# Target attention over 200 items: values as the stationary operand of the cross products, spread weights moving

## The edit

The roles of the two operands of the cross products are swapped: the values of two items (128 x 128) are the stationary operand, and their spread weights (128 x 32) move. The 25 items of a tile are taken as 12 pairs and a single one. The product has 128 partitions (two items x 64 numbers) and 32 columns (two items x 16 targets); a bank of PSUM holds those of four tiles. Two copies by ScalarE take the two diagonal blocks of 64 x 16 to the upper and lower 64 partitions of `mixed`, and the projection, with W_value's transpose twice above one another (128 x 64), adds them up. There are no picks. The softmax sums are spread likewise by GpSimd, one matmul per round makes them a column of 128, and its reciprocal scales the output in the last copy. VectorE's help in the last round is gone.

```diff
-    LATE = (3, 5, 7)
-    J = 5
-    GROUPS = LI // J
+    J = 2
+    GROUPS = (LI + J - 1) // J
     JM, JD = J * TB, J * D
     SQ = 32
     SCALE = float(D) ** -0.5
     MASKED = 100000000.0
 
-    assert LI % J == 0 and JM <= P and JD <= 512 and ROUNDS * RT * TB == B
+    assert JD == P and ST * JM <= 512 and ROUNDS * RT * TB == B
...
-        spread = sb("spread", [P, 2, ST, LI, TB])
-        recip = sb("recip", [JM, 2, ST])
-        crossed = sb("crossed", [JM, 2, JD])
-        mixed = sb("mixed", [D, P])
+        spread = sb("spread", [P, HALVES, HT, LI, TB])
+        sum_spread = sb("sum_spread", [P, RT, TB])
+        recip = sb("recip", [P, 1])
+        mixed = sb("mixed", [P, RT, TB])
...
-                        sp.wait_ge(cross_ready, RT * (r - 1) + HT * (j + 1))
+                        sp.wait_ge(cross_ready, HALVES * (r - 1) + j + 1)
...
-            sp.dma_start(wv_sb[:, :], w_value).then_inc(wv_in, 16)
+            for x in range(J):
+                sp.dma_start(wv_sb[:, x, :], w_value).then_inc(wv_in, 16)
...
 
             def body(r, first, left):
                 for k in range(2):
-                    for h in range(2):
+                    for h in range(HT):
+                        j = HT * k + h
                         pool.wait_ge(exps_ready, RT * r + ST * k + HT * (h + 1))
                         if not first:
-                            pool.wait_ge(cross_ready, RT * (r - 1) + ST * k + HT * (h + 1))
-                        t0 = HT * h
-                        n = 1 if not left and ST * k + t0 + 1 in LATE else HT
-                        w = weights[:, k, t0:t0 + n, :].rearrange("p t i -> p (t i)")
+                            pool.wait_ge(cross_ready, HALVES * (r - 1) + j + 1)
+                        w = weights[:, k, HT * h:HT * (h + 1), :]
                         nc.gpsimd.tensor_tensor(
-                            spread[:, k, t0:t0 + n, :, :].rearrange("p t i m -> p (t i) m"),
-                            w.unsqueeze(2).to_broadcast([P, n * LI, TB]),
-                            own[:, :].unsqueeze(1).to_broadcast([P, n * LI, TB]),
+                            spread[:, j, :, :, :],
+                            w.unsqueeze(3).to_broadcast([P, HT, LI, TB]),
+                            own[:, :].unsqueeze(1).unsqueeze(1).to_broadcast([P, HT, LI, TB]),
                             ALU.mult).then_inc(spread_ready, 1)
+                    if not first:
+                        pool.wait_ge(denom_ready, r)
+                    nc.gpsimd.tensor_tensor(
+                        sum_spread[:, ST * k:ST * (k + 1), :],
+                        weight_sum[:, k, :].unsqueeze(2).to_broadcast([P, ST, TB]),
+                        own[:, :].unsqueeze(1).to_broadcast([P, ST, TB]),
+                        ALU.mult).then_inc(sums_spread, 1)
 
...
-            def invert(r, k):
-
-
-                dve.wait_ge(denom_ready, 2 * r + k + 1)
-                nc.vector.reciprocal(recip[:, k, :], denom_ps[0:JM, ST * k:ST * (k + 1)]).then_inc(recip_ready, 1)
+            def invert(r):
+
+                dve.wait_ge(denom_ready, r + 1)
+                nc.vector.reciprocal(recip[:, :], denom_ps[:, 0:1]).then_inc(recip_ready, 1)
 
             def body(r, first, left):
                 for k in range(2):
...
-                    if k == 1:
-                        invert(r, 0)
-                    elif not first:
-                        invert(r - 1, 1)
                     dve.wait_ge(summed, HALVES * r + 2 * k + 2)
                     dve.wait_ge(bias_ready, step + 1)
+                    if k == 1 and not first:
+                        invert(r - 1)
...
-            def weigh_values(n):
-
-                k, t = divmod(LATE[n], ST)
-                dve.wait_ge(late_weights, k + 1)
-                dve.wait_ge(values_in[2 * k + t // HT], 16 * ROUNDS)
-                v = value_sb[2 * k + t // HT][:, t % HT, :].rearrange("p (i d) -> p i d", d=D)
-                w = query[k][:, t * LI:(t + 1) * LI]
-                nc.vector.tensor_tensor(v, v, w.unsqueeze(2).to_broadcast([P, LI, D]),
-                                        ALU.mult).then_inc(weighted, 1)
-                dve.wait_ge(weighted, n + 1)
-                nc.vector.tensor_reduce(out=partial[:, n, :], in_=v.rearrange("p i d -> p d i"),
-                                        axis=AX.X, op=ALU.add).then_inc(partial_ready, 1)
-
             rounds(dve, body)
-            for n, tile in enumerate(LATE):
-                if n == sum(x < ST for x in LATE):
-                    invert(ROUNDS - 1, 1)
-                weigh_values(n)
+            dve.wait_ge(out_copied, ROUNDS - 1)
+            invert(ROUNDS - 1)
...
-            nc.scalar.copy(wv_t[:, :], out_ps[0:D, 0:D]).then_inc(wv_copied, 1)
+            nc.scalar.copy(wv_t[:, :], turn_ps[:, 0:D]).then_inc(wv_copied, 1)
...
-                    act.wait_ge(spread_ready, HALVES * (r - 1) + 2 * (k + 1))
-                    act.wait_ge(denom_ready, 2 * (r - 1) + k + 1)
+                    act.wait_ge(spread_ready, HALVES * (r - 1) + HT * (k + 1))
+                    act.wait_ge(sums_spread, 2 * (r - 1) + k + 1)
...
-            def copy_mixed(r):
-                act.wait_ge(picked, RT * (r + 1))
-                nc.scalar.copy(mixed[:, :], mixed_ps[0:D, 0:P]).then_inc(mixed_copied, 1)
+            def copy_mixed(r, k, first):
+
+                act.wait_ge(cross_ready, HALVES * r + HT * (k + 1))
+                if not first:
+                    act.wait_ge(out_ready, r)
+                for x in range(J):
+                    rows = slice(x * D, (x + 1) * D)
+                    at = cross[k][rows, 0:ST * JM].rearrange("d (t i m) -> d t i m", t=ST, i=J)
+                    last = nc.scalar.copy(mixed[rows, ST * k:ST * (k + 1), :], at[:, :, x, :])
+                last.then_inc(mixed_copied, 1)
 
             def store_out(r):
                 act.wait_ge(out_ready, r + 1)
-                nc.scalar.copy(out_sb[:, :], out_ps[:, 0:D]).then_inc(out_copied, 1)
+                act.wait_ge(recip_ready, r + 1)
+                nc.scalar.mul(out_sb[:, :], out_ps[:, 0:D], recip[:, 0:1]).then_inc(out_copied, 1)
                 act.wait_ge(out_copied, r + 1)
                 act.dma_start(out_v[r], out_sb[:, :]).then_inc(out_stored, 16)
 
             def body(r, first, left):
                 for k in range(2):
-                    for t in range(ST):
-                        tile = RT * r + ST * k + t
-                        act.wait_ge(cross_ready, tile + 1)
-                        if t == 0:
-                            act.wait_ge(recip_ready, 2 * r + k + 1)
-                        if not (first and k == 0 and t < 2):
-                            act.wait_ge(picked, tile - 1)
-                        m, d = (TB, D) if late(left, k, t) else (JM, JD)
-                        nc.scalar.mul(crossed[0:m, t % 2, 0:d], cross[t % 2][0:m, 0:d],
-                                      recip[0:m, k, t:t + 1]).then_inc(cross_copied, 1)
-                        if k == 0 and t == 0 and not first:
-                            copy_mixed(r - 1)
-                        if k == 0 and t == 1 and not first:
+                    if k == 0:
+                        exps(r, 1, first)
+                        if not first:
                             store_out(r - 1)
-                        if t == 1:
-                            if k == 0:
-                                exps(r, 1, first)
-                                if not left:
-                                    keep_weights(1)
-                            elif left:
-                                exps(r + 1, 0, False)
-                                if left == 1:
-                                    keep_weights(0)
-                        if t == 1 and left:
-                            convert_mask(r + 1, k, False)
-                        if t == 2 and k == 1 and left == 2:
-                            cast_mask(r + 2, False)
-                        if t == 1 and left == 2:
-                            b0 = (r + 2) * P + k * P // 2
-                            spread_target(r + 2, k, target_t[:, bass.ds(b0, P // 2)], False)
+                    elif left:
+                        exps(r + 1, 0, False)
+                    copy_mixed(r, k, first)
+                    if left:
+                        convert_mask(r + 1, k, False)
+                    if k == 1 and left == 2:
+                        cast_mask(r + 2, False)
+                    if left == 2:
+                        b0 = (r + 2) * P + k * P // 2
+                        spread_target(r + 2, k, target_t[:, bass.ds(b0, P // 2)], False)
 
                 if not first:
                     act.wait_ge(out_stored, 16 * r)
 
             rounds(act, body)
-            copy_mixed(ROUNDS - 1)
             store_out(ROUNDS - 1)
...
-            pe.wait_ge(wv_in, 16)
-            nc.tensor.transpose(out_ps[0:D, 0:D], wv_sb[:, :], ident[0:D, 0:D]).then_inc(turned_wv, 1)
```

(165 more changed lines are left out.)

## The program it belongs to

```python
def _L0_rec_ref(target_key, item_keys, item_values, mask, W_target, W_item, W_value):
    # target_key (2048, 64), item_keys and item_values (2048, 200, 64), mask (2048, 200) of 0 and 1
    scaler = jnp.float32(D) ** 0.5          # D = 64
    q = target_key @ W_target.T
    k = jnp.einsum('bld,ed->ble', item_keys, W_item)
    v = jnp.einsum('bld,ed->ble', item_values, W_value)
    scores = jnp.einsum('bd,bld->bl', q, k) / scaler
    scores = scores + -100000000.0 * (1.0 - mask.astype(scores.dtype))
    w = jax.nn.softmax(scores, axis=1)
    return jnp.einsum('bl,bld->bd', w, v)
```

## The kernel as it stood

| | |
|---|---|
| time, median of 3 runs | 600.93 us (600.57 to 601.23) |
| the profiled execution: span, first to last instruction | 595.5 us |
| TensorE matmul (PE) busy | 568.1 us (95%) |
| TensorE weight load (PEld) busy | 368.0 us (62%) |
| VectorE (DVE) busy | 496.8 us (83%) |
| ScalarE (ACT) busy | 161.6 us (27%) |
| GpSimd (POOL) busy | 98.4 us (17%) |
| HBM read | 211.93 MB, 357 GB/s over the span |
| main load queue | 91.7% of the 16 DMA engines' span |
| mean granted TensorE clock | 0.956 of full |

### Profiler output for the unedited kernel

The page is one execution under the profiler, slowest core; times in us unless marked ns, Lnnn a source line. Parts: engine busy times, 40 slices in busy tenths (PEclk is TensorE's granted clock), DMA queues, the critical chain, the costliest instruction groups (busy, mean ns, idle before and its releaser), DMA issues.

```text
span 595.5 us, 8960 instructions
## 1 busy us (share of the span) xinstructions
PE 568.1 (95%) x3139; PEld 368.0 (62%) x3139; DVE 496.8 (83%) x329; ACT 161.6 (27%) x505; POOL 98.4 (17%) x72
## 2 busy tenths in 40 slices
PE   2739999999999999999999999999999999999997
PEld 2626666666666666666666666666666666666664
DVE  0999996979689697989959699895968969897766
ACT  3402312223231232323123232312323123232221
POOL 1022202122220222222022222202222022221210
PEclk9999989999798999999799899989979899997998
DMA  8999999999899999999999899997989999997640
GB/s 321 397 419 393 415 338 420 375 381 414 290 421 353 363 403 372 411 369 400 351 374 399 334 395 377 404 382 301 409 301 420 351 356 407 371 415 291 232 148 2
DMA packets 39961, 212.58 MB, mean 357 GB/s; under 512 B 4880, under 2 KB 7056, under 8 KB 39952
## 3 DMA queue, kind: packets, MB, share of 16 engines
q1 hardware_dynamic: 37648, 211.94, 91.7%
q10 hardware_dynamic: 2304, 0.53, 0.4%
HBM read 211.93 MB, written 0.52 MB: 357 GB/s over the span
## 4 chain that ended last, share of the span: by engine, by line
PE 93%; DVE 5%; DMA 1%; ACT 0%; SPq 0%; issue 0%; DVEq 0%; ACTq 0%
PE cross L484 63%; PE mixed_ps L506 15%; PE mask_ps L451 7%; PE query L432 6%; DVE key L252 2%; DVE dots L256 2%; DMA wi_sb<-in_L_rec_W_item 1%; PE out_ps L523 1%; DVE partial L294 0%; PE denom_ps L516 0%; DVE value L291 0%; ACT target_t L314 0%; PE cross L441 0%; ACT target_rep L320 0%; SPq L185 0%
## 5 line engine op out<-in xcount | busy, mean ns | idle before, releaser
L484 PE MATMUL cross<-value,spread 128*80 128x320 f32 x1250 | 387.0, 459 | 0.0
L484 PEld LDWEIGHTS cross<-value,spread 128*80 128x80 f32 x1250 | 185.9, 157 | 135.4 <-issue 20.2
L252 DVE TENSOR_TENSOR key<-key,query 128x3200 f32<-128x3200 f32 x64 | 222.2, 3472 | 15.5 <-PE query L432 14.9
L256 DVE TENSOR_REDUCE dots<-key 128x50 f32<-128x3200 f32 x64 | 223.1, 3486 | 2.2
L216 POOL TENSOR_TENSOR spread<-weights,own 128x800 f32<-128x800 f32 (+1 forms) x64 | 95.7, 1517 | 479.9 <-ACT weights L360 479.9
L393 ACT ACTIVATE crossed<-cross,recip 80x320 f32<-80x320 f32 (+1 forms) x128 | 66.2, 518 | 355.3 <-PE cross L484 353.9
L506 PEld LDWEIGHTS mixed_ps<-ident,crossed 80*64 80x64 f32 x1256 | 85.5, 141 | 37.7 <-issue 35.6
L506 PE MATMUL mixed_ps<-ident,crossed 80*64 80x16 f32 x1256 | 98.1, 214 | 0.2 <-ACT crossed L393 0.2
L240 DVE RECIPROCAL recip<-denom_ps 80x4 f32<-80x4 f32 x32 | 5.7, 178 | 69.5 <-PE denom_ps L516 69.5
L451 PE MATMUL mask_ps<-mask_f,place 16*128 16x200 f32 x256 | 51.1, 350 | 0.0
L432 PE MATMUL query<-w_query,target_rep 64*128 64x64 f32 x256 | 38.4, 296 | 12.7 <-DVE key L252 8.6
(11 more groups left out here) (33 smaller groups left out, 78.7 us busy)
## 6 DMA issues: line engine op xcount, KB each, us to landing
key<-in_r_item_keys SPq DMA_DIRECT2D x64, 1600.0 KB, 11.8
value<-in_r_item_values SPq DMA_DIRECT2D x64, 1600.0 KB, 8.5
mask_raw<-in_r_mask SPq DMA_DIRECT2D x16, 100.0 KB, 10.4
out<-out_sb ACTq DMA_DIRECT2D x16, 32.0 KB, 6.9
target_sb<-in_r_target_key SPq DMA_DIRECT2D x1, 384.0 KB, 9.5
target_sb<-in_r_target_key SPq DMA_DIRECT2D x1, 128.0 KB, 6.8
wt_sb<-in_L_rec_W_target SPq DMA_DIRECT2D x1, 16.0 KB, 6.4
wi_sb<-in_L_rec_W_item SPq DMA_DIRECT2D x1, 16.0 KB, 6.2
```

The source lines that it names most:

```text
L252: nc.vector.tensor_tensor(key_sb[j][:, :, :, :], key_sb[j][:, :, :, :], q.unsqueeze(2).to_broadcast([P, HT, LI, D]), ALU.mult).then_inc(mu ...
L256: nc.vector.tensor_reduce(out=dots[:, k, h * HT * LI:(h + 1) * HT * LI], in_=key_sb[j][:, :, :, :].rearrange("p t i d -> p (t i) d"), axis ...
L484: last = nc.tensor.matmul(cross[t % 2][0:JM, 0:JD], spread[:, k, t, g * J:(g + 1) * J, :].rearrange("p i m -> p (i m)"), value_sb[j][:, t ...
```

## Timing with the edit

New time over old: 1.513, so slower.

The changed kernel takes 909.48 us (909.42 to 909.99, 4 runs) against 601.08 us before (median of 4 runs, one more than above): a ratio of 1.513, with a 95% interval of 1.510 to 1.516. The forecast was 566 us.

What follows compares the result with a forecast made beforehand. TensorE bounds the kernel before; after, it needs 506 us plus some 15, and loads limit: 545 us, about 3 start, about 10 tail and 3 collisions give a 561 us span, plus 5.4 makes 566 us, range 551 to 588.

Steps and rivals of the forecast that it cites:

- That TensorE bounds the kernel before, and which work goes away: TensorE, kernel before: busy 568.1 of 595.5 us; cross products (387.0 us) and picks (98.1 us) are replaced by new passes.
- The number of cross passes: Cross products after the change: 26 passes per tile instead of 10, 3328 in all.
- The price of a pass: New cross passes on TensorE: 0.132 us for each of 3072, 0.07 us for 256 small ones, 423 us in all.
- What sets the price of a load-bound pass: TensorE query and pick passes: the weight load sets the pitch, 0.12 to 0.15 us and 0.06 us.
- The sum: TensorE after the change: 423 + 83 = 506 us busy, plus some 15 us of start and small waits.
- the rest of TensorE's work: Mask, queries, projection and denominators on TensorE: about 83 us, kept unchanged after the change.
- its idle time: TensorE's start and small waits after the change: some 15 us.
- The two tiles of matmuls behind the last load: End of the kernel: 3.4 us of matmuls, within a tail of about 10 us behind the last value tile.
- the time over the span: Whole kernel: measured time exceeds the span by 5.4 us, as before, taking 561 us to 566 us.
- That the loads would be the next limit: Loads after the change: 212.6 MB at 390 GB/s take 545 us and replace TensorE as the limit.
- The way to the other side: Rival, new passes: short moves don't hide behind 128x128 loads, about 0.16 us each, time about 613 us; chance of slower 0.09.

## Afterwards

### Why the prediction was wrong

**Main cause.** The changed kernel runs TensorE at 1.2 GHz from start to end, where the kernel before ran it near 2.4 GHz. Its passes load 128 columns and move only 32, and this stream neither brought the clock up nor held it. With 128 columns moved per pass instead of 32 (the same data four times, one copy used), the kernel took 565.8 us instead of 909.5, the pass came every 0.131 us instead of 0.217, and untouched query matmuls fell from 62.6 to 37.5 us. Of the roughly 344 us between the two kernels, 287 us (723.7 - 436.8) lie in the cross passes and 52 us in the mask and query passes.

The Trainium skill, "TensorE: Matmul & The Clock Gate", section "What's actually happening", says that the throttled state is the default and that activity releases it. The traces agree on the start: 16 mask passes take 5.70 us at first in both kernels, and 2.97 us behind the first wide passes of the kernel before. In the changed kernel, with TensorE's matmul row 98% busy and its weight loads 95%, they take 5.70 us at 321 us too.

**That TensorE bounds the kernel before, and which work goes away: right.** The picks (98.1 us) and their copies on ScalarE are gone; ScalarE's busy time fell from 161.6 to 111.0 us. The number of cross passes, 3328, was right.

**The price of a pass, 0.12 to 0.15 us: the step that failed.** Measured were 0.217 us. I read the price from query and pick passes that stood among wide cross passes, at the upper clock level, and carried it to a kernel in which no wide cross pass is left; the forecast has no term for the clock at all. What sets the price of a load-bound pass was read rightly: with bursts of wide matmuls put between them, 26 unchanged new passes took 3.10 us where the clock was 1.00, 0.113 us each and a little under the 0.132 of the forecast, and 5.63 us where it was 0.50, 0.21 us each. What I left out is that the wide passes which the change removes were what kept the clock up. The first tile of the kernel before shows it: slow passes until the wide ones come (5.70 us for 16 mask passes), fast ones behind them (2.97 us). With bursts of wide passes put back the clock was up again part of the time, 0.693 on average.

**The sum.** In the terms of the forecast, cross passes are 723.7 us instead of 423 (+301), the rest of TensorE's work 164.7 instead of 83 (+82), its idle time 19.5 instead of 15 (+4): 521 + 387 = 908 us, the span. The kernel with 128 columns moved, at the upper level most of the time (0.927 on average), comes near the forecast in its total, a span of 563.8 us against 561, but that is in part luck. The forecast had TensorE busy 506 us and the loads as the limit; there TensorE was busy 544.7 us and was the limit. Two small terms of the forecast were off and nearly cancel. The two tiles of matmuls behind the last load are 52 passes, 6.6 us by the forecast's own price and not 3.4. And the time over the span, put at 5.4 us, was 2.1 us for the changed kernel and 2.0 us for the one with 128 columns.

**That the loads would be the next limit: only nearly so.** In that faster kernel the main load queue was busy 95.3% of the span, at 377 GB/s, but TensorE was busy 97% and worked on for some 20 us behind the last loads. Both are full; TensorE still ends last. In the changed kernel itself the loads never mattered (62.2%).

**The way to the other side named the direction, for another reason.** It was a load that doesn't hide behind a short move, 0.16 us a pass and 613 us. Two kernels exclude it: the same load with a longer move took 0.131 us, and the unchanged pass took 0.113 us where the clock was 1.00. It was also far too small, as 0.217 us were measured: the lower level takes nearly twice as long for the new pass (0.21 against 0.113 us), and it slows every other matmul too.

**Could the clock have been foreseen?** Its sign was in the trace of before: equal mask passes at 5.70 and 2.97 us, split by the first wide cross tile. Later in the same trace the clock falls 11 times, 9 of them within 4 us of the start of a mask group, and its average was 0.956. In the case below, the wide cross tile behind the group takes 4.58 us in place of 2.92. The forecast uses none of this. The kernel before, TensorE's timeline and one stretch (engines' busy times; then granted clock, DMA share, GB/s):

```profile
75.84 2.92 PE L484 MATMUL cross<-value,spread 128*80 128x320 f32 x10
78.69 2.97 PE L451 MATMUL mask_ps<-mask_f,place 16*128 16x200 f32 x16
...
82.28 4.58 PE L484 MATMUL cross<-value,spread 128*80 128x320 f32 x10
...
82.00:86.00 4.00, 4.00 (x14) 2.17 (x14) 4.00 (x2) 0.26 (x1) 0.00 (x0) 0.57 0.98 305
```

A dense start wouldn't have helped: with 24 passes of 512 columns ahead of the first cross product the clock was up, fell to 0.50 some 3 us into the cross passes, and the kernel took 917.7 us. Moving 64 columns didn't help either (921.4 us). Which property of the stream counts, the columns moved or the time that they take beside the loads, these runs don't separate.

### What to carry to other kernels

Before making the moving side of TensorE's passes short, ask what then keeps its clock up: a pass price read among wide matmuls holds only at their clock. Compare matmuls that the change doesn't touch, in both traces: when they slow down as well (here by 1.78 and 1.63), neither a wait nor the new shape explains it, and the clock is the first suspect. If TensorE is held at its lower level by narrow moves, widening them can win a lot (32 to 128 columns: 909.5 to 565.8 us, now faster than the 601 us before the change), and it is cheap to try even with columns that nobody needs. It doesn't have to: 64 columns took 921.4 us.

### What the runs showed of the hardware

- The granted clock in the records can read 1.00 through a kernel that runs at 1.2 GHz throughout. The tell-tale is 881 passes in 200 us here, against 882 in the kernel with a dense start, whose records read 0.50. The Trainium skill, "TensorE: Matmul & The Clock Gate", section "Seeing it yourself", warns that such events have been observed to be unreliable; this case is an example.
- The clock falls around the few mask passes, which use 16 rows, even in the kernel that moves 128 columns: within some 4 us of the start of 13 of its 15 mask groups behind the first cross products. That the mask passes cause the fall wasn't tried. Its stretches around one such group (PE, PEld, DVE, ACT, POOL busy; then granted clock, DMA share, GB/s):

```profile
305.00:312.00 7.00, 7.00 (x59) 6.50 (x57) 6.57 (x8) 3.90 (x13) 1.99 (x2) 1.00 1.02 420
312.00:315.00 3.00, 3.00 (x18) 2.93 (x17) 2.97 (x2) 0.00 (x0) 1.31 (x2) 0.79 1.05 290
315.00:318.00 3.00, 3.00 (x11) 2.52 (x10) 3.00 (x2) 0.00 (x0) 0.00 (x0) 0.50 1.00 393
318.00:324.00 6.00, 6.00 (x42) 5.81 (x42) 5.09 (x2) 0.31 (x1) 0.00 (x0) 0.79 1.02 418
```

The mask group runs from 312.72 us for 4.74 us, where the kernel before needs 2.97 us for most of its groups; the cross passes behind it start at 0.50. In the kernel before, between wide passes of 320 columns, the fall comes in 9 of 15 cases and mostly behind the group.

- A pass that loads 128 columns costs hardly more when it moves more, as far as tried. At the lower level 3328 passes took 723.7 us with 32 columns moved and 736.5 us with 64. At the upper level a pass takes 0.113 us with 32 moved and 0.123 us with 128, as 104 of them ran in 12.80 us:

```profile
298.96 12.80 PE L453 MATMUL cross<-spread,value 128*128 128x128 f32 x104
```
